# An MLP moved into the block of the attention layers before it, with a new order of the first loads and identity products at the start

**Profiler page.** The page is one execution under the profiler, slowest core; times in us unless marked ns, Lnnn a source line. Parts: engine busy times, 40 slices in busy tenths (PEclk is TensorE's granted clock), DMA queues, the critical chain, the costliest instruction groups (busy, mean ns, idle before and its releaser), DMA issues. The chain is left out here.

```text
span 442.9 us, 9302 instructions; the slowest of 8 cores (437.7 to 442.9 us)
## 1 busy us (share of the span) xinstructions
PE 389.6 (88%) x3260; PEld 327.8 (74%) x3260; DVE 271.4 (61%) x1047; ACT 224.0 (51%) x748; POOL 239.0 (54%) x218
## 2 busy tenths in 40 slices
PE   2699995888689999878999999998889958999997
PEld 1366685777578887676889788986658957898985
DVE  2787555887897687647433775457884269783402
ACT  2686635897766759447444665428473402210100
POOL 3378650787963445766351466468884077555000
PEclk9999999799969999969999999999999997999999
DMA  7403226220510000242120011120200133340002
GB/s 200 162 1 114 78 96 152 77 96 2 190 49 4 1 1 3 95 166 97 49 96 2 1 48 51 47 96 2 96 1 1 19 101 102 135 145 1 1 0 95
DMA packets 9517, 29.64 MB, mean 67 GB/s; under 512 B 1152, under 2 KB 1280, under 8 KB 9472
## 3 DMA queue, kind: packets, MB, share of 16 engines
q1 hardware_dynamic: 9184, 28.77, 20.0%
q10 hardware_dynamic: 288, 0.28, 0.4%
HBM read 28.00 MB, written 1.05 MB: 66 GB/s over the span
## 5 line engine op out<-in xcount | busy, mean ns | idle before, releaser
L1211 POOL TENSOR_TENSOR t_probs<-t_probs,t_recip 128x512 f32<-128x512 f32 x80 | 85.6, 1074 | 79.3 <-DVE t_recip L1091 79.0
L162 POOL TENSOR_TENSOR w_lo<-stage,w_hi 128x512 fp32r<-128x512 f32 (+1 forms) x75 | 99.8, 1355 | 37.0 <-DVE w_hi L155 21.8
L1009 ACT ACTIVATE t_probs<-t_masked,t_neg_max 128x128 f32<-128x128 f32 (+1 forms) x256 | 106.2, 418 | 15.5 <-DVE t_neg_max L1084 15.5
L1084 DVE CUSTOM_DVE_ANT_0 t_masked<-t_sc,mask 128x128 f32<-128x128 f32 (+1 forms) x256 | 67.2, 319 | 13.2 <-issue 13.0
L911 PE MATMUL t_mm<-identity,t_probs 128*128 128x128 f32 x320 | 51.4, 291 | 17.7 <-POOL t_probs L1211 17.6
L911 PEld LDWEIGHTS t_mm<-identity,t_probs 128*128 128x128 f32 x320 | 36.9, 146 | 28.8 <-POOL t_probs L1211 23.1
L1009 ACT ACTIVATION_READ_ACCUMULATOR t_probs<-t_masked,t_neg_max 128x1 f32 x256 | 48.5, 189 | 0.0
L73 PE MATMUL t_mm<-xT_hi,w_hi 128*128 128x256 f32 x144 | 42.5, 295 | 0.8 <-DVE xT_lo L1042 0.8
L74 PE MATMUL t_mm<-xT_lo,w_hi 128*128 128x256 f32 x144 | 41.3, 287 | 0.0
L75 PE MATMUL t_mm<-xT_hi,w_lo 128*128 128x256 f32 x144 | 41.2, 286 | 0.0
L155 DVE CAST w_hi<-stage 128x512 fp32r<-128x512 f32 (+1 forms) x45 | 29.0, 693 | 12.9 <-DMA stage<-in_weights 12.1
(11 more groups left out here) (198 smaller groups left out, 1005.9 us busy)
## 6 DMA issues: line engine op xcount, KB each, us to landing
stage<-in_weights SPq DMA_DIRECT2D x37, 512.0 KB, 3.4
stage<-in_ctxT SPq DMA_DIRECT2D x4, 512.0 KB, 3.9
l_c_sb<-in_ctx SPq DMA_DIRECT2D x4, 256.0 KB, 8.0
x_cur<-in_x SPq DMA_DIRECT2D x4, 256.0 KB, 8.4
r<-in_ctx SPq DMA_DIRECT2D x2, 512.0 KB, 8.4
out<-m_y SPq DMA_DIRECT2D x4, 256.0 KB, 2.0
t_rows<-in_rows SPq DMA_DIRECT2D x1, 896.0 KB, 6.7
t_rows<-in_rows SPq DMA_DIRECT2D x1, 768.0 KB, 3.9
```

Source lines behind the costliest of these rows:

```text
L162: pool.tensor_tensor(lo, source(self.stage(n)), as_f32(hi), ALU.subtract).then_inc(self.lo_done, 1)
L1009: last = act.activation(probs[:, t % RING, cols], masked[:, t % RING, cols], ACT.Exp, scale=-1.0, bias=neg_max[:, t % RING, n:n + 1], accu ...
L1084: last = dve.tensor_tensor_reduce(out=masked[:, t % RING, cols], in0=sc[t % TOGETHER][:, cols], in1=mask, scale=-1.0, scalar=-MASKED, op0= ...
L1211: pool.tensor_tensor(p, p, recip[:, t % RING, 0:H].unsqueeze(2).to_broadcast([P, H, BANK // H]), ALU.mult).then_inc(scaled, 1)
```

**Starting point.**

| what | value |
|---|---|
| median of 3 runs | 446.26 us (445.59 to 446.51) |
| profiled execution | 444.66 us; span of the slowest core (5) 442.9 us; spans of the others from 437.7 us |
| busy share of the span | TensorE 88%, VectorE 61%, GpSimd 54%, ScalarE 51% |
| TensorE, 0 to 15 us | busy 5.21 us |
| TensorE, 352 to 374 us | busy 15.61 us of 22, granted clock 0.84 |
| TensorE, 374 to 418 us | busy all of it, granted clock 1.00 |

**Reference program.**

```python
# layer 0: instance norms, 1x1 convolutions, one softmax of 512 x 512 per batch, residual
# layer 1: grouped-query attention, 32 heads; layer 2: attention, 16 heads, gated
# layer 3: latents x attend to context and latents, 16 heads
attn_out = attn_out @ out_w + out_b + residual
out = rmsnorm(attn_out, postnorm_w)
out = gelu(out @ mlp_w1 + mlp_b1) @ mlp_w2 + mlp_b2      # 512 -> 2048 -> 512
return out + residual
```

**Modification.** The function `mlp` with its block becomes a class `Mlp`, whose five programs are called at the end of those of the token layers, in the same block. Its `up` tiles are the four banks of scores, its `down` tiles the three banks of projections and that of the attention output. `h` and the halves of `hT` lie over q1, k1, v and masked; the bias over `mask1`, `y` over `probsT`. Its instructions and their order are those of before; new are three waits in place of the seam. In layer 0 its weights are loaded by SyncE's queue, second, instead of ScalarE's; and TensorE makes four identity products before and four after the two products that fold the weights.

```diff
@@ layer 0, sync
             for b in range(B):
                 sp.dma_start(c_sb[:, b, :], a["ctx"][b]).then_inc(c_loaded[b], 16)
+                if b == 0:
+                    sp.dma_start(w_sb[:, :, :], a["l0_weights"]).then_inc(w_loaded, 16)
                 sp.dma_start(core.x[:, b, :], a["x"][b]).then_inc(x_loaded[b], 16)
@@ layer 0, scalar
-            act.dma_start(w_sb[:, :, :], a["l0_weights"]).then_inc(w_loaded, 16)
             act.dma_start(core.cols[:, :], a["cols"]).then_inc(core.cols_loaded, 16)
@@ layer 0, tensor
+            def spin(count):
+
+                for _ in range(count):
+                    pe.matmul(sc[0][:, 0:P], identity[:, :], identity[:, :], start=True, stop=True)
+
+            pe.wait_ge(made, 2)
+            spin(4)
             pe.wait_ge(w_loaded, 16)
             pe.wait_ge(core.cols_loaded, 16)
             pe.matmul(sc[2][:, 0:P], Wl, WoT, start=True, stop=True)
             pe.matmul(sc[3][:, 0:1], WoT, core.col("bl"), start=True, stop=True).then_inc(folded, 1)
-            pe.wait_ge(made, 2)
+            spin(4)
@@ the MLP
+class Mlp:
...
+    def __init__(self, nc, core, out, banks, h, hT, down_bias, y):
...
+    def sync(self, sp):
+        core = self.core
+        sp.dma_start(self.down_bias, core.a["rows4"].partition_broadcast(P)).then_inc(self.bias_loaded, 16)
+        for name in self.LOADS:
+            for n in range(2):
+                core.stream.load(sp, (name, n))
...
+    def tensor(self, pe, down_free):
...
+            else:
+                if part == 0:
+                    down_free(pe)
...
+    def scalar(self, act):
+        core, h, up = self.core, self.h, self.up
+        for f in range(F // P):
+            at_least(act, self.h_kept, f - 1)
...
+    def vector(self, dve):
...
+        for name, part in (("up2", 0), ("down1", 1), ("up3", None), ("down2", 2), ("down3", 3)):
+            split_weight(name)
+            if part is not None:
+                split_h(part)
...
@@ the token layers
+        with ExitStack() as attention:
+            own = lambda name, shape: attention.enter_context(nc.sbuf_tensor(f"t_{name}", shape, F32))
+            q_sb = [core.q0, own("q1", [P, DC * GP])]
+            k_sb = [core.k0, own("k1", [P, 2048])]
+            v_sb = [own(f"v{k}", [P, 2048]) for k in range(2)]
+            masked = own("masked", [P, RING, BANK])
+
+        h = sb("h", [P, 2, B * P])
+        hT = [sb(f"hT_{part}", [P, 2, Mlp.FP, B * P], F32R) for part in ("hi", "lo")]
...
+        mlp = Mlp(nc, core, out, (sc, mm + [o_ps]), h, hT, core.mask1[:, :, :].rearrange("p b k -> p (b k)"), probsT[:, 0:B, :])
...
+            mlp.sync(sp)
...
+            def down_free(pe):
+
+                jobs.wait_kept(pe, mm_kept, jobs.names)
+                pe.wait_ge(o_kept, UNITS)
...
+            pe.wait_ge(max_done, TILES)
+            jobs.wait_kept(pe, mm_kept, [("r", 5, b) for b in range(G)])
+            mlp.tensor(pe, down_free)
...
+            jobs.wait_kept(act, mm_kept, [("u", f) for f in range(mlp.EARLY)])
+            mlp.scalar(act)
...
+            mlp.vector(dve)
...
+            mlp.gpsimd(pool)
```

More of the change, by code:

```diff
@@ L664, in at, with split_weight, split_h, gpsimd @@
     return FIRST[max(0, session)] + slot if session >= 0 else -1
-def token_layers(core, r):
+class Mlp:
+    PARTS = 4
+    FP = F // P // PARTS
+    ORDER = [("up", 0), ("up", 1), ("down", 0), ("up", 2), ("down", 1), ("up", 3), ("down", 2), ("down", 3)]
+    EARLY = 8
+    LOADS = ("up2", "down1", "up3", "down2", "down3")
+    def __init__(self, nc, core, out, banks, h, hT, down_bias, y):
+        self.core, self.out = core, out
+        self.up, self.down = banks
+        self.h, self.hT, self.down_bias, self.y = h, hT, down_bias, y
+        sem = lambda name: nc.alloc_semaphore(f"m_{name}")
+        self.bias_loaded = sem("bias_loaded")
+        self.up_done, self.gelu_done, self.h_hi_done, self.h_kept = (sem(n) for n in ("up_done", "gelu_done", "h_hi_done", "h_kept"))
+        self.down_done, self.residual_ready, self.result = (sem(n) for n in ("down_done", "residual_ready", "result"))
+        FP = self.FP
+        self.outlives = {"down1": (self.up_done, FP), "up3": (self.up_done, 2 * FP), "down2": (self.down_done, B), "down3": (self.up_done, 3 * FP)}
+    def sync(self, sp):
[4 more added lines that the diff above has]
+                core.stream.load(sp, (name, n))
+        for b in range(B):
+            sp.wait_ge(self.result, b + 1)
+            sp.dma_start(self.out[b], self.y[:, b, :]).then_inc(core.stored, 16)
+        sp.wait_ge(core.stored, 16 * B)
+    def tensor(self, pe, down_free):
+        core, FP, hT, up, down = self.core, self.FP, self.hT, self.up, self.down
+        rT = core.xT, core.cT
+        for kind, part in self.ORDER:
+            name = f"{kind}{part}"
+            pe.wait_ge(core.stream.lo_done, core.stream.split_by((name, 1)))
+            hi, lo = (chunks(t[:, :], DC) for t in core.weight(name))
+            if kind == "up":
+                for n in range(FP):
+                    f = part * FP + n
+                    at_least(pe, self.gelu_done, f - 3)
+                    for g in range(GROUPS):
+                        if g or f >= self.EARLY:
+                            last = core.project(pe, up[f % 4][:, g * GP:(g + 1) * GP], (hi, lo), slice(n * P, (n + 1) * P), rT[g])
+                    last.then_inc(self.up_done, 1)
+            else:
+                if part == 0:
+                    down_free(pe)
+                for b in range(B):
+                    tokens = slice(b * P, (b + 1) * P)
+                    for n in range(FP):
+                        if b == 0:
+                            pe.wait_ge(self.h_kept, part * FP + n + 1)
+                        last = split_product(pe, down[b][:, :], hT[0][:, part % 2, n, tokens], hT[1][:, part % 2, n, tokens], hi[:, n, :], lo[:, n, :],
+                                             part == 0 and n == 0, part == self.PARTS - 1 and n == FP - 1)
+                    last.then_inc(self.down_done, 1)
+    def scalar(self, act):
+        core, h, up = self.core, self.h, self.up
+        for f in range(F // P):
+            at_least(act, self.h_kept, f - 1)
+            early = GP if f < self.EARLY else 0
+            if early:
+                act.activation(h[:, f % 2, 0:GP], core.up_early[:, f, :], ACT.Gelu_apprx_tanh)
+            act.wait_ge(self.up_done, f + 1)
+            act.activation(h[:, f % 2, early:], up[f % 4][:, early:], ACT.Gelu_apprx_tanh, bias=core.col("up", f)).then_inc(self.gelu_done, 1)
+    def vector(self, dve):
+        core, FP, h, hT = self.core, self.FP, self.h, self.hT
+        def split_weight(name):
+            if name in self.outlives:
+                dve.wait_ge(*self.outlives[name])
+            for n in range(2):
+                core.stream.make_hi(dve, (name, n))
+        def split_h(part):
+            at_least(dve, self.down_done, B * (part - 1))
+            for n in range(FP):
+                f = part * FP + n
+                dve.wait_ge(self.gelu_done, f + 1)
+                dve.tensor_copy(hT[0][:, part % 2, n, :], h[:, f % 2, :]).then_inc(self.h_hi_done, 1)
+                dve.wait_ge(self.h_hi_done, f + 1)
+                dve.tensor_tensor(hT[1][:, part % 2, n, :], h[:, f % 2, :], as_f32(hT[0][:, part % 2, n, :]), ALU.subtract).then_inc(self.h_kept, 1)
+        for name, part in (("up2", 0), ("down1", 1), ("up3", None), ("down2", 2), ("down3", 3)):
+            split_weight(name)
+            if part is not None:
+                split_h(part)
+        for b in range(B):
+            dve.wait_ge(self.down_done, (self.PARTS - 1) * B + b + 1)
+            dve.wait_ge(self.residual_ready, b + 1)
+            dve.tensor_tensor(self.y[:, b, :], self.down[b][:, :], core.x[:, b, :], ALU.add).then_inc(self.result, 1)
+    def gpsimd(self, pool):
+        core = self.core
+        pool.wait_ge(self.bias_loaded, 16)
+        for b in range(B):
+            pool.tensor_tensor(core.x[:, b, :], core.x[:, b, :], self.down_bias, ALU.add).then_inc(self.residual_ready, 1)
+        for name in self.LOADS:
+            for n in range(2):
+                for cut in core.stream.cuts((name, n)):
+                    core.stream.make_lo(pool, (name, n), cut)
@@ L669, in token_layers @@
+def token_layers(core, r, out):
     nc, a, stream, identity = core.nc, core.a, core.stream, core.identity
@@ L1255, in _ @@
                 stream.make_lo(pool, name, cut)
[L1258 to L1368, removed]
@@ L1375, in program @@
         r = stack.enter_context(nc.sbuf_tensor("r", [P, B, D], F32))
-        token_layers(core, r)
-        mlp(core, out)
+        token_layers(core, r, out)
 def layout(inputs):
```

**After the run.** Run time went down by 2.4%.

The changed kernel takes 0.9762 of the time of the kernel before, interval 0.9741 to 0.9782: about 435.8 us against 446.4 us, 10.6 us less. The profiled execution took 436.06 us, with a span of 433.7 us on its slowest core (core 3).

A forecast was written before the change was run, and what follows sets the result against it. The prediction took TensorE to bound the kernel where the change acts. From 446.26 us it took 8.3 us for the stretch around the seam and 0.5 us for the start: 437.5 us, range 434.8 to 441.0.

The forecast's parts named there:

- The main cause: At the MLP's first gelu tile: TensorE's 6.20 us wait for a split behind VectorE's casts goes, down0 moving from 372.04 to 362.8.
- The seam: Between token layers and MLP: without it TensorE starts block 0 at 350.94 us, saving 0.82 us.
- The term of 8.3 us: From the end of the token layers to down0: 9.2 us earlier, taken as 8.3 us, all reaching the end.
- splits two to four may be late by a microsecond or two: VectorE's later splits of the gelu tiles in the MLP: possible lateness, for which 8.3 us was taken instead of 9.2.
- the 4.70 read before: VectorE's four casts of up2, slowed by GpSimd: taken as 4.70 us, ending near 355.6 us.
- The start: First products of layer 0: identity products may win some time; 0.5 us gained, between 1 lost and 1.5 gained.
- the two costs that were feared: At the start: four identity products between the fold and Mm, and x one place later in the queue; at worst 1 us.
- the cold clock: At the start: the reason given for the first two products taking 2.05 us against 1.12 later.

**Why the prediction was right, and where its terms were off.**

The main cause, as forecast: TensorE's 6.2 us wait after its sixth MLP block (one block is the products of 128 hidden features) is gone, and with it the half clock behind it. From the MLP's first product to the first of down0 (the first part of the second weight matrix) the cores took 19.4 to 21.1 us before (mean 20.25) and 11.6 us after, 8.7 us less, and all later work moved forward by that, since TensorE never waits in it. The wait came from the order of VectorE's program: the splits of the gelu tiles into high and low parts stood behind the casts of up2, weights that TensorE needs only after down0, and these casts waited for loads that began only behind the seam, where every engine waits for all others; ScalarE's third gelu tile, which TensorE's seventh block waits for, needs the first split, as its tile has two buffers. With those two loads alone moved ahead of the seam, the old kernel took 436.8 us against 446.0; with the loads as late as ever and only the splits put ahead of the casts, 437.1 us. These two runs show the cause from both sides.

The seam. The forecast gave it 0.82 us on TensorE, and no more. TensorE's idle time ahead of the MLP's first product was 0.82 us before and 0.20 after. The two runs that hold the rest of the change, the two loads moved and the new start alone, multiply to 0.9774 (0.9798 for the loads, 0.9976 for the start) against 0.9762 for all of it, which leaves about 0.5 us. A second pair says the same: the old kernel with the new start took 0.9976 of the time before (0.9964 to 0.9988), the changed kernel with all loads of the MLP held back 0.9963 (0.9948 to 0.9977), 0.6 us less without the seam. The intervals are too wide to tell either from nothing. Joining the programs, sharing PSUM banks and memory, is what allows the early loads in this kernel's form, but its own worth is at most about that.

The term of 8.3 us for this stretch, seam included, was too small: it measured 9.3 (8.7 for the wait and the half clock, 0.6 for TensorE's shorter idle time at the seam). The step that failed was that "splits two to four may be late by a microsecond or two", for which 0.9 us had been taken off. The casts took 3.94 us, not the 4.70 read before, with GpSimd's additions over by 351.2 us; and GpSimd had finished with up2 at 357.4 us, so from the second on the splits ran at 0.41 and 0.69 us (high and low half), where the second had still taken 1.49 and 1.67 before. TensorE did not wait for one of them.

The start (identity products ahead of the first real ones, and a new order of the loads), taken as 0.5 us, measured 1.1 (444.95 us with the new start alone). The mechanism held in part: in the changed kernel's execution the first pair of products took 1.12 to 1.92 us on six cores, where it had taken 2.05 on all, and still 2.07 on two. With the new start alone it was quicker on two cores of eight in the profiled execution, and the first scores came 0.43 us earlier as a mean; over four executions with the new start and four without, 0.86 us. So the size of this gain is measured, and its way through the kernel only in part shown. Of the two costs that were feared, one did not come and the other was small. x, one place later in the queue, was read by VectorE at 6.81 us as a mean of the cores against 6.99 before. The second four identity products held the first product up by about 0.3 us on two cores and not at all on the other six: on the slowest core the columns were there 3.5 us earlier than on the slowest before (ScalarE's first use of them at 4.09 us instead of 7.57), and the fold ended at 5.85 us. With the new order of the loads alone the time was 1.0008 of before (0.9989 to 1.0026), no difference, so the products carry this gain. The prediction called the slow rate there the cold clock: the durations would fit it (2.05 us against 1.12 later), but the granted clock of the first 15 us reads 1.00 in both traces, so the rows don't show the clock itself.

Together 9.3 and 1.1 make 10.4 us of the 10.6 measured; the forecast of 437.5 us was 1.7 us too high and its range held.

What the forecast did not see is what made the old wait as long as it was. With up2's loads held back until the token layers were done, the changed kernel lost only 3.7 us; with the broadcast of the bias held back too, 5.3 us more, 444.2 us in all. So more than half of the wait's cost came from a 256 KB broadcast ahead of the first piece of weights, from GpSimd's four additions falling into the casts, and from the half clock behind the longer wait. No run separates these three, but the traces of the two runs' slowest cores give their sizes. With the bias held back too, VectorE's casts began 6.7 us after the MLP's first product instead of 3.8 and took 5.8 us instead of 3.7; these 5.0 us are the whole difference of TensorE's waits, 7.6 against 2.6 us. The other 1.8 us of the later down0 (21.3 us after the first product against 14.4) came behind the wait, mostly at half clock.

**What to carry to other kernels.**

When an engine works in order, list what its next ten instructions wait for and who needs each result first: here a cast needed in 20 us stood, waiting for a load, ahead of a split needed in 6. Either end cures it, the earlier load or the other order, and moving two loads gave 9.0 of the 10.6 us without joining any blocks. When loads move, look at small broadcasts and additions beside them as well: what is queued ahead of a load and what runs on GpSimd beside VectorE made 5.0 of the 7.6 us that TensorE stood without the seam.

**What the runs showed of the hardware.**

- A broadcast of one row to 128 partitions (256 KB) ahead of a 512 KB piece in the same queue: the piece was there 6.0 us after its issue, against 3.35 us without it. The broadcast moved at 87 to 120 GB/s once it ran; the pieces behind it ran at 381 to 434.
- Four casts of 128x512 took 1.43 us with GpSimd idle, 3.94 us with GpSimd splitting beside them, and 4.7 to 5.9 us with its additions there too; one cast of h took 0.43 us alone and 1.5 us beside GpSimd. The Trainium skill's page "SBUF — State Buffer", section "SBUF: two separate sides", says that VectorE and GpSimd share one pair of ports, and that for a VectorE instruction in a two-port mode or with two SBUF inputs it is an exclusive lock held for a whole instruction. The durations here agree: a cast of 0.43 us grows by about one microsecond, near the length of a GpSimd instruction (1.3 to 1.5 us).
- Half clock behind a wait: after a stand of 6.2 us the granted clock read 0.50 and the two MLP blocks that followed took 5.05 us instead of 2.96. After stands of 2.4 to 2.7 us, in one and the same execution, it stayed at 1.00 on four cores and fell to 0.50 on four; these took 15.4 to 15.8 us from the MLP's first product to down0's, the others 14.3 to 14.5. Equal waits of a few microseconds need not cost the same.
- With four identity products at 3.1 us and four behind the fold, the next pair of products took 1.12 us on one core, 1.66 to 1.92 on five and 2.07 on two, in one and the same execution; without them it took 2.04 to 2.08 us on every core. The Trainium skill ("TensorE: Matmul & The Clock Gate", section "What's actually happening") says that the number of slow first products varies from run to run. The rows agree: with the new start alone the pair took 1.12 us on one core of eight, in the changed kernel with the MLP's loads held back 1.12 or 1.13 on five.
